# Moving the second layer's preparation inside the steps, and the split of the first values forward

### What is the reference?

```python
xn = layernorm(x, scale, bias)
q = softmax(heads(xn @ Wq + bq), axis=-1)       # over a head's 32 or 64 features
k = softmax(heads(masked(xn @ Wk + bk)), axis=time)
v = heads(masked(xn @ Wv + bv))
att = einsum('bhse,bhsd->bhed', k, v)
y = einsum('bhtd,bhed->bhte', q, att)           # back to (16, 512, 512)
scale, shift = split(silu(cond) @ W_emb + b_emb)
h = layernorm(y) * (1 + scale) + shift
x = x + silu(h) @ W_out + b_out
```

### What was edited?

On ScalarE `v_hi(0)` and `query_exp(0)` go ahead of `k_hi(0)` and of the fourth x of the next row; on VectorE `v_lo(0)` goes ahead of the second queries (`query_after(1)`). ScalarE issues six of the second layer's weight loads in the middle of a step (after `h_hi(1)`) instead of at its end. VectorE does the second layer's preparation between the output sums of the step before (after the second or the third sum) instead of at the start of a step; the output weight's bound and scale go from `key1` and `late` of step 16 to places between its sums, and TensorE's `column_max(1, WO)` from `query0` to behind the last output product of that step.

```diff
@@ ScalarE, step @@
                 if A:
+                    query_exp(0)
+                    v_hi(0)
                     k_hi(0)
-                    query_exp(0)
                 if N:
                     x_next(3)
-                if A:
-                    v_hi(0)
                 h_hi(0)
                 tanh(2)
...
                     q_hi(0)
                 h_hi(1)
+                also("middle")
                 tanh(3)
...
-            extras = {2: {"end": lambda: film_early(0)}, 3: {"key1": lambda: film_early(1), "end": lambda: film_early(2)},
-                      4: {"end": film_late},
-                      6: {"key1": lambda: second_weight(WK), "end": lambda: second_weight(WQ)}, 7: {"key1": lambda: second_weight(WV)},
+            extras = {2: {"middle": lambda: film_early(0)}, 3: {"key1": lambda: film_early(1), "middle": lambda: film_early(2)},
+                      4: {"middle": film_late},
+                      6: {"key1": lambda: second_weight(WK), "middle": lambda: second_weight(WQ)}, 7: {"key1": lambda: second_weight(WV)},
                       12: {"end": lambda: split_weight(1, WK)}, 14: {"key1": lambda: split_weight(1, WQ)},
-                      15: {"key1": lambda: split_weight(1, WV), "end": last_weight}, 16: {"end": lambda: split_weight(1, WO)}}
+                      15: {"key1": lambda: split_weight(1, WV), "middle": last_weight}, 16: {"end": lambda: split_weight(1, WO)}}
@@ VectorE, step @@
                 silu(0)
                 if A:
+                    v_lo(0)
                     query_after(1)
-                    v_lo(0)
                 silu(1)
...
                 written(1)
+                also("written1")
                 written(2)
+                also("written2")
                 written(3)
...
-            def second_film():
+            def film_first():
                 film_read(1, 1)
-                film(1)
+                film_rows_first(1)
+
+            def film_second():
+                film_rows_second(1)
+                spread_max(1, FILM)
...
-            extras = {5: {"start": lambda: film_read(1, 0)}, 6: {"start": second_film, "key1": lambda: film_scale(1)},
-                      8: {"start": second_norm}, 9: {"start": lambda: weight_shift(1, WK)}, 10: {"start": lambda: weight_shift(1, WQ)},
-                      11: {"start": lambda: weight_shift(1, WV)}, 12: {"start": lambda: weight_bound(1, WK), "key1": scale_key},
-                      13: {"start": lambda: weight_bound(1, WQ), "key1": scale_query},
-                      14: {"start": lambda: weight_bound(1, WV), "key1": scale_value},
-                      16: {"key1": lambda: weight_bound(1, WO), "late": scale_output}}
+            extras = {4: {"written2": lambda: film_read(1, 0)}, 5: {"written1": film_first, "written2": film_second},
+                      6: {"key1": lambda: film_scale(1)}, 7: {"written2": second_norm},
+                      8: {"written2": lambda: weight_shift(1, WK)}, 9: {"written2": lambda: weight_shift(1, WQ)},
+                      10: {"written2": lambda: weight_shift(1, WV)}, 11: {"written2": lambda: weight_bound(1, WK)},
+                      12: {"key1": scale_key, "written2": lambda: weight_bound(1, WQ)},
+                      13: {"key1": scale_query, "written2": lambda: weight_bound(1, WV)},
+                      14: {"key1": scale_value}, 16: {"written1": lambda: weight_bound(1, WO), "written2": scale_output}}
@@ TensorE, step @@
                 for t in range(NT):
                     output(t)
+                    also(f"output{t}")
...
-                      14: {"key1": lambda: column_max(1, WV)}, 16: {"query0": lambda: column_max(1, WO)}}
+                      14: {"key1": lambda: column_max(1, WV)}, 16: {"output3": lambda: column_max(1, WO)}}
```

### What did one profiled run look like?

The page is one execution under the profiler, slowest core; times in us unless marked ns, Lnnn a source line. Parts: engine busy times, 40 slices in busy tenths (PEclk is TensorE's granted clock), DMA queues, the critical chain, the costliest instruction groups (busy, mean ns, idle before and its releaser), DMA issues.

```text
span 1622.7 us, 29080 instructions
## 1 busy us (share of the span) xinstructions
PE 1571.9 (97%) x9442; PEld 799.0 (49%) x9442; DVE 1347.7 (83%) x2588; ACT 818.4 (50%) x1460; POOL 1047.4 (65%) x1089
## 2 busy tenths in 40 slices
PE   7899999989999999999989999999999999999998
PEld 3445544544445544455544555555455555545554
DVE  6988887788887978988889888888888888888876
ACT  4665445434554435565545644445555544455532
POOL 3676665556665656767767766666766666667644
PEclk9999999999999999999999999999999999999999
DMA  9556876567855767666786666767666666666555
GB/s 293 113 113 152 205 165 148 131 166 172 167 127 137 159 127 158 132 146 144 156 174 128 147 156 150 161 147 164 136 148 149 155 160 150 148 151 143 122 110 143
DMA packets 598655, 245.66 MB, mean 151 GB/s; under 512 B 544822, under 2 KB 553030, under 8 KB 598556
## 3 DMA queue, kind: packets, MB, share of 16 engines
q1 hardware_dynamic: 591756, 234.98, 65.0%
q10 hardware_dynamic: 6800, 9.44, 1.9%
HBM read 76.44 MB, written 33.69 MB: 68 GB/s over the span
## 4 chain that ended last, share of the span: by engine, by line
PE 67%; DVE 15%; issue 5%; POOL 5%; SPq 4%; DMA 3%; ACT 1%; DVEq 0%; POOLq 0%; ACTq 0%
PE ps L1559 57%; PE ps L1606 4%; PE ps L1626 4%; DVE yh L1152 2%; SPq L309 2%; POOL xr L481 1%; DVE yh L1210 1%; SPq L299 1%; DVE qf L1183 1%; DVE ybs L1133 1%; POOL qf L481 1%; DVE Vs L1214 1%; DMA x_mid<-xr 1%; DVE rq L1188 1%; PE ps L1531 1%
## 5 line engine op out<-in xcount | busy, mean ns | idle before, releaser
L1559 PE MATMUL ps<-wsp,xT 128*128 128x512 f16 x3072 | 677.9, 380 | 16.2 <-DVE Vs L1214 12.4
L1559 PEld LDWEIGHTS ps<-wsp,xT 128*128 128x128 f16 x3072 | 296.5, 98 | 372.4 <-DVE Vs L1214 22.2
L1559 PE MATMUL ps<-xT,wsp 128*128 128x512 f16 x1536 | 355.5, 381 | 2.7 <-DMA xT<-khl 2.7
L1559 PE MATMUL ps<-wsp,hT 128*128 128x512 f16 x1536 | 337.6, 379 | 3.2 <-DMA hT<-hhl 3.0
L481 POOL TENSOR_TENSOR xr<-xin,bo 128x512 f32<-128x512 f32 x128 | 160.3, 1283 | 165.7 <-DMA x_mid<-xr 78.6
L705 ACT ACTIVATE kf<-kf,nkmax 128x512 f32<-128x512 f32 x128 | 91.8, 717 | 327.9 <-DVE nkmax L1128 327.8
L1559 PEld LDWEIGHTS ps<-wsp,hT 128*128 128x128 f16 x1536 | 149.8, 98 | 185.1 <-DMA hT<-hhl 4.5
L1559 PEld LDWEIGHTS ps<-xT,wsp 128*128 128x128 f16 x1536 | 147.1, 98 | 164.5 <-issue 7.9
L481 POOL TENSOR_TENSOR qf<-qf,rq 128x512 f32<-128x512 f32 x128 | 171.5, 1340 | 75.1 <-DVE rq L1198 75.1
L481 POOL TENSOR_TENSOR qhl<-qf,qhl 128x512 f16<-128x512 f32 x126 | 150.2, 1192 | 101.1 <-ACT qhl L765 101.1
L481 POOL TENSOR_TENSOR xh<-xh 128x512 f16<-128x512 f32 x126 | 154.3, 1225 | 84.2 <-ACT xh L697 84.1
(11 more groups left out here) (149 smaller groups left out, 2014.0 us busy)
## 6 DMA issues: line engine op xcount, KB each, us to landing
gb<-film_rows SPq DMA_DIRECT2D x32, 512.0 KB, 4.6
x_mid<-xr SPq DMA_DIRECT2D x64, 256.0 KB, 5.0
xin<-x_mid SPq DMA_DIRECT2D x16, 1024.0 KB, 5.5
out<-xr SPq DMA_DIRECT2D x64, 256.0 KB, 4.4
xin<-in_x SPq DMA_DIRECT2D x15, 1024.0 KB, 5.3
madd<-in_mask_BxS_ik SPq DMA_DIRECT2D x16, 256.0 KB, 3.8
wsp<-in_L_cond_W_emb ACTq DMA_DIRECT2D x4, 1024.0 KB, 6.1
madd<-in_mask_BxSx_fk SPq DMA_DIRECT2D x16, 256.0 KB, 3.4
```

The costliest lines, as they stand in the source:

```text
L1559: last = mm(ps[:, into, :], stationary(a, k), moving(b, k), start=(n == 0), stop=(n == 11))
```

### What were the times without the change?

| what | value |
|---|---|
| time, median of 3 runs | 1628.39 us (1625.61 to 1630.17) |
| the profiled execution's own time | 1626.06 us |
| its span in the trace | 1622.7 us |
| TensorE busy in matmuls | 1571.9 us, 97% |
| VectorE busy | 1347.7 us, 83% |
| ScalarE busy | 818.4 us, 50% |
| GpSimd busy | 1047.4 us, 65% |
| granted TensorE clock, mean | 0.996 |

### What was predicted before the run?

The prediction took TensorE to bound the kernel, with only its waits and the clock lost after them to win. Gains of 8, 4 and 2 us, less 2 us for step 17, took 1628.4 to 1616 us, range 1608 to 1627.

### What happened to the run time?

Run time went down by 0.55%.

The changed kernel takes 1618.59 us, the median of five runs (1615.32 to 1621.78), against 1628.39 us before; the ratio is 0.9945 with a 95% interval of 0.9924 to 0.9966. So it is faster, by 9.8 us in the medians.

What follows compares the result with a forecast made beforehand.

Steps and rivals of the forecast that it cites:

- What bounds the kernel: Whole kernel: TensorE bounds it, so the change can win no more than its waits and the clock lost after them.
- The loads: Megabyte loads at a step's end move away from key moves: 2 us gained of 6.4 us waiting for transposed keys.
- The early split of the first values: Third query product's PSUM bank, freed by the values' split: earlier split gains 8 of 12.4 us waiting for low half.
- The conditioning rows in step 6: Step 6, half this VectorE work now precedes the third output sum: 4 of 6.0 us gained, wait and slow matmuls.
- The output weight's later scale: Step 17: the scale waits for TensorE's last output product, so the weight's split comes later, costing 2 us.
- The other side: Preparation delays ten steps' sums, stores, keys by about 1 us each, early values gain nothing: 1638 us; slower given 0.10.

### Why was the prediction right in its sum and wrong in its parts?

The prediction was 1616 us, and the kernel takes 1618.6. The main cause of the gain is the move of the five megabyte loads from the end of a step to its middle: with these loads alone moved the kernel took 1617.57 us against 1626.66 (ratio 0.9947, the change's own is 0.9945), and with them alone put back the changed kernel took 1631.24, against 1628.30 for the kernel before in the same set of runs (ratio 1.0012, 0.9998 to 1.0026). So the other parts together bring nothing. That the total came out so near is luck: two of its four terms were far off, one each way.

*What bounds the kernel.* The prediction said that TensorE bounds it and that only its waits can be won. That held: TensorE's busy time is 1571.9 us before and 1570.9 after.

*The loads, counted at 2 of the 6.4 us of waits for transposed keys.* This is the term that was mis-sized most. The prediction saw that the loads leave the key moves alone, and took a third of the wait for it. With the loads alone moved the waits vanish altogether, and the median falls by 9.1 us. In the kernel before, ScalarE issued a megabyte load 0.4 to 1.0 us ahead of the fourth key transpose in five steps, and that transpose landed 6.4 to 7.9 us after its issue where 3.3 us is usual, each time 0.8 to 1.0 us after the load; the next attention product waits for just this transpose. The Trainium skill, page "DMA: Bandwidth & Descriptors", section "Issuing engines are not separate DMA queues", says that DMAs run on the same 16 engines and interleave, whichever engine started them. The trace agrees that ScalarE's load slows SyncE's transposes, and shows more: the keys did not land before the load had (845.6 against 844.7 us). In the middle of a step the load falls beside transposes that are needed later. By the traces the five steps with these waits are 6.8 us shorter. The rest is spread over many steps with both signs (1.4 us less in step 1, 1.4 less in step 7, 2.1 more in step 16) and was not traced to a cause; step 1 holds no load, so part of it is chance.

*The early split of the first values, counted at 8 of the 12.4 us.* The third query product waits for a PSUM bank that this split frees, so the prediction took an earlier split for an earlier product. This step failed. The wait did fall, by 9.9 us, as the prediction wanted. But it expected only that part of the delay "will come out at a later wait", and all of it did: the waits for the transposed h, the queries and y rose by 11.7 us. The prediction looked at the wait of TensorE and not at what the early split makes VectorE wait for: VectorE now stands still 25.3 us, instead of 2.1, until ScalarE has made the high half.

```profile
DVE Vs L1214 <- ACT Vs L755: 25.3, 9, 5.8
```

That this standstill makes the later results late is likely, but it was not run apart from ScalarE's new order. Taken out of the changed kernel, the early split moves the time by 0.2 us (1618.81); alone in the kernel before it costs 4 us (1632.64 against 1628.30). The prediction named the clock lost behind waits and gave it no share in this term: in the changed kernel the granted clock did rise with the early split, to 0.998 or 0.999 from 0.994 to 0.997, but the time is the same; in the kernel before it did not rise (0.991 to 0.996 with the split, 0.992 to 0.996 without).

*The conditioning rows in step 6, counted at 4 of 6.0 us.* The prediction held that TensorE's product of y waits 4.19 us there because VectorE makes these rows first, and that half of them could be made while VectorE waits anyway. Mechanism and size were about right. With the rows alone put back, the wait in step 6 was 4.12 us instead of 2.23, the step 3.3 us longer, and the kernel took 1624.02 us. In the kernel before, the clock was also low behind that wait: the granted clock was 0.62 on average, between the levels of 1.2 and 2.4 GHz, from 352 to 357 us, and twelve matmuls took 4.38 us instead of 2.59 (window, length, each engine's busy us, granted clock, DMA share and GB/s):

```profile
352.00:357.00 5.00, 5.00 (x24) 2.19 (x23) 3.06 (x9) 2.04 (x4) 2.45 (x7) 0.62 0.84 297
```

*The output weight's later scale, counted at 2 us lost in step 17.* Right in kind, too small: step 17 lost 3.7 us, and with the scale put back it returned to 47.75 us. GpSimd starts the low half of that weight 4.1 us after the start of step 17's attention product (889.99 against 885.93 us), where it was 0.2 us ahead of it before (895.71 against 895.87), and the row statistics of the next x stand behind it in the same queue. First before, then after:

```profile
895.71 4.51 POOL L481 TENSOR_TENSOR wsp<-wsp 128x512 f16<-128x512 f32 x4 [1.75 <-ACT wsp L682]
```

```profile
889.99 4.50 POOL L481 TENSOR_TENSOR wsp<-wsp 128x512 f16<-128x512 f32 x4 [6.26 <-ACT wsp L682]
```

*The other side, preparation ahead of the fourth sum costing a microsecond in each of ten steps.* Its 1638 us is the time before plus these ten; with the prediction's own terms for the conditioning rows, the keys and the scale kept, it would have been 1634. In steps 9 to 11, which follow such a piece, the wait for y rose by 0.6 us at one step, by none at the next and by 0.7 at the third, and the changed kernel without the early values has no such rise there (0.45, 0.45 and 0.23 us), while the kernel before with the early values alone, its preparation in the old places, has it (1.33, 1.34 and 1.03 us). So it came from the early values, not from the preparation. In steps 5, 8 and 12 to 14, which follow other moved pieces, the traces of before and after have the same 251.3 us in sum; these pieces were not run by themselves.

So the sum came out because a gain that was given too small a term (2 for some 9 us) made good for one that was given too large a one (8 for about 0 in the changed kernel).

### What carries over to other kernels?

A megabyte load is placed by what else is in the DMA queues when it flies: issue it where the transfers beside it have slack, and not just ahead of the one transfer that the next product waits for. Before an operation is moved forward to end one engine's wait, ask what the engine that runs it will now wait for; on a nearly full engine a wait in mid-queue can make every result behind it late. And a sum that comes out is no proof of its terms: only runs of single parts told these apart.

### What did the runs show of the hardware that was not expected?

A transpose that SyncE issued 0.76 us after a megabyte load of ScalarE landed 0.8 us after that load, 7.6 us after its issue instead of 3.3; in all five such pairs of the kernel before the transpose landed 0.8 to 1.0 us after the load. The load was slowed as well, from 5.4 to 7.5 us.

The clock does not answer to the length of a wait alone. Behind a wait of 2.12 us in step 13, in the run with the output weight's scale put back, the granted clock was 0.71 on average over 4 us, between the levels of 1.2 and 2.4 GHz; behind one of 2.23 us in step 6 of the changed kernel it stayed 1.00, the upper level. In both TensorE had done the same just before: a key product of twelve matmuls in 2.75 us and two small matmuls in 0.38 us. The window of the changed kernel:

```profile
343.00:349.00 6.00, 3.77 (x29) 2.19 (x27) 5.59 (x22) 3.45 (x10) 4.67 (x6) 1.00 0.20 62
```

Even one and the same wait can go either way. In step 1 TensorE waits 3.05 us for the first values in the kernel before and in the one with the loads alone moved, after the same products at the same pace. Around the end of that wait the granted clock was 0.62 on average in the first trace and 1.00 in the second:

```profile
109.00:113.50 4.50, 2.92 (x8) 1.05 (x9) 4.50 (x8) 4.33 (x8) 3.65 (x4) 0.62 0.89 91
```

```profile
109.00:113.50 4.50, 3.20 (x15) 1.49 (x16) 4.50 (x7) 4.06 (x7) 3.74 (x4) 1.00 0.88 91
```

So a difference of a microsecond or two in one step of two single traces can be chance.
